# Two chained transformer layers on one core: the pipeline behind narrow attention in 34 steps for 50

**Profiler page.** How to read it: one execution, slowest core, us unless ns; L and a number is a source line. 1 busy time by engine, 2 the same in 40 slices (tenths; PEclk the granted TensorE clock), 3 DMA queues, 4 the chain that set the end, 5 groups by cost and what they waited for, 6 DMA issues and landing times. The chain is left out here.

```text
span 794.1 us, 12779 instructions
## 1 busy us (share of the span) xinstructions
PE 670.3 (84%) x4418; PEld 531.6 (67%) x4454; DVE 445.7 (56%) x971; ACT 279.7 (35%) x639; POOL 190.8 (24%) x226
## 2 busy tenths in 40 slices
PE   6579897675688999998998998488988699999993
PEld 5346554454366889887887887255555588888882
DVE  1243576667766554654653564333562367777777
ACT  3023644743415351550460442012344422222220
POOL 4011001211102340540450432111210123343421
PEclk9579998798799999999999999655998989999997
DMA  6996700000000100110110001863530001111101
GB/s 195 209 302 165 180 16 1 8 27 1 0 1 1 28 17 28 38 35 1 37 39 0 1 2 47 211 142 80 121 81 3 0 10 51 40 59 40 40 20 53
DMA packets 36892, 46.23 MB, mean 58 GB/s; under 512 B 4336, under 2 KB 28784, under 8 KB 36848
## 3 DMA queue, kind: packets, MB, share of 16 engines
q1 hardware_dynamic: 36336, 45.52, 21.5%
q10 hardware_dynamic: 512, 0.13, 0.1%
HBM read 31.81 MB, written 13.63 MB: 57 GB/s over the span
## 5 line engine op out<-in xcount | busy, mean ns | idle before, releaser
L1547 DVE TENSOR_REDUCE nmx<-pS 128x4 f32<-128x1024 f32 (+1 forms) x48 | 58.7, 1224 | 110.0 <-PE pS L520 109.9
L1278 ACT ACTIVATE pbuf<-pTO 128x1024 f32<-128x1024 f32 x48 | 49.1, 1023 | 110.5 <-PE pTO L540 110.4
L1121 POOL TENSOR_TENSOR pbuf<-pbuf,rinv 128x512 f32<-128x512 f32 x48 | 49.9, 1040 | 150.2 <-DVE rinv L1590 150.2
L1268 ACT ACTIVATE pbuf<-pS,nmax 128x128 f32<-128x128 f32 (+1 forms) x128 | 52.3, 417 | 92.5 <-DVE nmax L1584 92.4
L1127 POOL TENSOR_TENSOR rstd<-veps,mhalf 128x2 f32<-128x2 f32 x24 | 16.7, 697 | 209.7 <-DVE veps L1612 209.7
L1385 ACT ACTIVATE sg<-pS 128x512 f32<-128x512 f32 x34 | 20.3, 597 | 103.6 <-PE pTO L733 52.2
L920 PEld LDWEIGHTS pG<-wr,hid 128*128 128x128 f32 x408 | 53.3, 191 | 5.0 <-issue 2.5
L1960 DVE SCALAR_TENSOR_TENSOR X<-pG,cwe,X 128x256 f32<-128x256 f32 x136 | 56.2, 476 | 0.0
L920 PE MATMUL pG<-wr,hid 128*128 128x256 f32 x408 | 54.4, 283 | 2.2 <-DVE X L1960 2.2
L873 PE MATMUL pG<-stk,qr 128*128 128x512 f32 x192 | 51.5, 407 | 5.3 <-DVE prT L1763 3.2
L733 PE MATMUL pS<-XTr,wr 128*128 128x512 f32 x204 | 54.2, 402 | 0.0
(11 more groups left out here) (200 smaller groups left out, 1419.1 us busy)
## 6 DMA issues: line engine op xcount, KB each, us to landing
stk<-qk_stacks SPq DMA_DIRECT2D x64, 192.0 KB, 4.6
wqkv<-in_wexp SPq DMA_DIRECT2D x17, 384.0 KB, 3.0
qk_stacks<-kr SPq DMA_DIRECT2D x8, 512.0 KB, 4.6
qk_stacks<-qr SPq DMA_DIRECT2D x8, 512.0 KB, 4.1
ww<-in_wwide SPq DMA_DIRECT2D x8, 512.0 KB, 3.6
qk_stacks<-kr SPq DMA_DIRECT2D x8, 256.0 KB, 3.3
qk_stacks<-qr SPq DMA_DIRECT2D x8, 256.0 KB, 2.6
X<-in_x SPq DMA_DIRECT2D x4, 256.0 KB, 2.8
```

What stands on the lines that cost most here:

```text
L1121: pool.tensor_tensor(v, v, rinv[:, u % N_P, 0:n].unsqueeze(2).broadcast_to(list(v.shape)), ALU.mult).then_inc(normed.sem, 1)
L1268: e = act.activation(dst[:, h, :], src[:, h, :], ACT.Exp, bias=nmax[:, u % N_P, h:h + 1], accum_out=rsum[:, u % N_P, h:h + 1])
L1278: act.activation(pexp[:, n % N_E, :, :], pTT[:, :, :], ACT.Exp).then_inc(n_exp.sem, 1)
L1547: dve.reduce_max(dst, pSS[:, :, :].rearrange("p e (h k) -> p e h k", h=4 if kind == "first" else 2), AX.X, negate=True).then_inc(n_max.sem, 1)
```

**Starting point.**

| | us |
|---|---|
| median of 3 runs (797.03 to 807.71) | 799.33 |
| the profiled execution: its own time | 796.11 |
| the profiled execution: span of the profile | 794.1 |
| PE busy | 670.3 (84%) |
| PE weight loads busy | 531.6 (67%) |
| DVE busy | 445.7 (56%) |
| ACT busy | 279.7 (35%) |
| POOL busy | 190.8 (24%) |

**Reference program.**

```python
x = _layernorm(x + _L0_attn_ref(x, ...))    # 16 heads of 16, causal ("narrow attention", sub-layer 0)
x = _layernorm(x + _L0_xattn_ref(x, ...))   # kv = ctx@Wk.T+bk; sim = (x@kv)@kv.T/16
                                            # LN(sim)*gamma+beta, then softmax: the softmax itself is added (1)
x = _layernorm(x + _L0_ffn_ref(x, ...))     # x normed and rounded to 8 bits; ternary weights
                                            # silu(xq@sign(Wg).T) * (xq@sign(Wu).T) @ sign(Wd).T, 1024 wide (2)
x = _layernorm(x + _L1_attn_ref(x, ...))    # 16 query heads of 128, 4 key heads ("wide attention", 3)
x = _layernorm(x + _L1_xattn_ref(x, ...))   # narrow attention again, keys and values from a context (4)
x = _layernorm(x + _L1_ffn_ref(x, ...))     # 16 experts of 128, top 4, and a shared one (5)
```

**Patch.** Only the numbers of steps move; no operation is added, dropped or resized. `T_LAG` goes from 13 to 11 and `SH` from 15 to 9. The gated softmax and the feed-forward of a batch end at `o - SH` = 33 in place of 49. Operations that stood one or two steps after what they need now often stand in the same step on another engine (PE, then ACT, then DVE). The four feed-forward units are one step apart, not two. The projections of wide attention begin at step 61 (before: 82), its scores at 77 (before: 98). Cut to its core:

```diff
-T_LAG = 13
-SH = T_LAG + 2
+T_LAG = 11
+SH = T_LAG - 2
...
-        WIDE_AT = 67 + SH
-        WIDE_FROM = 83 + SH
-        WIDE_READY = 89 + SH
+        WIDE_AT = 52 + SH
+        WIDE_FROM = 68 + SH
+        WIDE_READY = 74 + SH
-        LAST_AT = {0: 50 + SH, 4: 20 + SH}
+        LAST_AT = {0: 34 + SH, 4: 19 + SH}
...
-            return (o - at) // 2 if 0 <= o - at < 8 and (o - at) % 2 == 0 else None
+            return o - at if 0 <= o - at < 4 else None
...
 (PE: gated_softmax, feed_forward, background, stream)
-                if o == 20:
+                if o == 19:
                     pe.wait_ge(x_done[0], b + 1)
                     transpose_batch(X[:, 2 * b:2 * b + 2, :], "x1T", b)
-                if o == 22:
+                if o == 20:
                     result(pe, "x1T", b)
-                if o == 24:
+                if o == 21:
                     result(pe, "ctx", b)
-                if o == 34:
+                if o == 26:
                     pe.wait_ge(f_step, 10 * b + 10)
-                for at, which in ((36, "gate"), (37, "up")):
+                for at, which in ((27, "gate"), (27, "up")):
-                k = f_unit(o, 39)
+                k = f_unit(o, 28)
-                if o in (43, 47):
-                    q = (o - 43) // 4
+                if o in (30, 32):
+                    q = (o - 30) // 2
-                        if o == 6 * half + 7:
+                        if o == 6 * half + 6:
                             turn_max(sub, b, half)
-                        if o == T_LAG + 6 * half + 9:
+                        if o == T_LAG + 6 * half + 7:
                             turn_out(sub, b, half)
-                    at = pair(sub, s - T_LAG - 6)
+                    at = pair(sub, s - T_LAG - 5)
...
 (ACT: gated_softmax 19, 23, 25, 28 -> 18, 20, 21, 22; silu at 37 -> 27; prT copy at 40 -> 28)
...
 (POOL: roots at 18, 26, 29, 31, 48 -> 17, 21, 23, 24, 32)
...
 (DVE: gated_softmax and feed_forward)
-                if o == 26:
+                if o == 21:
                     result(dve, "sim", b)
-                if o == 27:
+                if o == 22:
                     dve.wait_ge(x1_rstd, b + 1)
-                if o == 29:
+                if o == 23:
                     dve.wait_ge(x1_exp, b + 1)
-                if o == 30:
+                if o == 24:
                     ln_apply(1, b)
-                if o == 31:
+                if o == 24:
                     dve.wait_ge(x_done[1], b + 1)
-                if o == 32:
+                if o == 25:
                     dve.wait_ge(f_rstd, b + 1)
-                k = f_unit(o, 38)
+                k = f_unit(o, 27)
-                k = f_unit(o, 41)
+                k = f_unit(o, 28)
-                if o in (44, 48):
-                    q = (o - 44) // 4
+                if o in (30, 32):
+                    q = (o - 30) // 2
-                if o == 49:
+                if o == 33:
                     ln_apply(2, b)
-                if sub == 0 and stop > 3 and WIDE_AT < s <= WIDE_AT + QPG + 2:
-                    n = s - 1 - WIDE_AT
+                if sub == 0 and stop > 3 and WIDE_AT <= s < WIDE_AT + QPG + 2:
+                    n = s - WIDE_AT
```

More of the change, by code:

```diff
@@ L752, in background @@
                     for half in range(2):
-                        if o == 6 * half + 7:
+                        if o == 6 * half + 6:
                             turn_max(sub, b, half)
-                        if o == T_LAG + 6 * half + 9:
+                        if o == T_LAG + 6 * half + 7:
                             turn_out(sub, b, half)
-                    if o == SH + 15:
+                    if o == SH + 16:
                         for half in range(2):
@@ L1172, in background @@
                                            ALU.add).then_inc(x_biased, 1)
-                    if sub == 0 and o == 52 + SH and stop > 3:
+                    if sub == 0 and o == 36 + SH and stop > 3:
                         low_activations(0, b, xt_wide)
                     o -= SH
-                    if o == 18:
+                    if o == 17:
                         ln_root(sub, b)
-                    if sub == 4 and o == 22 and stop > 5:
+                    if sub == 4 and o == 21 and stop > 5:
                         low_activations(4, b, XTr)
                     if sub == 0 and stop > 1:
-                        if o == 26:
+                        if o == 21:
                             pool.wait_ge(x1_step, 8 * b + 3)
                             pool.tensor_tensor(xrs[:, :], xve[:, :], mhalf[:, 0:2], ALU.pow).then_inc(x1_rstd, 1)
-                        if o == 29:
+                        if o == 23:
                             ln_root(1, b)
                     if sub == 0 and stop > 2:
-                        if o == 31:
+                        if o == 24:
                             pool.wait_ge(f_step, 10 * b + 3)
                             pool.tensor_tensor(frs[:, :], fve[:, :], mhalf[:, 0:2], ALU.pow).then_inc(f_rstd, 1)
-                        if o == 48:
+                        if o == 32:
                             ln_root(2, b)
@@ L1333, in gated_softmax @@
             def gated_softmax(b, o):
-                if o == 19:
+                if o == 18:
                     if b == 0:
@@ L1340, in gated_softmax @@
                     act.activation(kvT[:, :], bank[0:L, 0:S], ACT.Identity, bias=bk[:, 0:1]).then_inc(gread[n], 1)
-                if o == 23:
+                if o == 20:
                     bank, n = full(act, "ctx", b)
                     act.activation(oT[:, :], bank[0:L, 0:S], ACT.Copy, scale=D ** -0.5).then_inc(gread[n], 1)
-                if o == 25:
+                if o == 21:
                     if b > 0:
@@ L1348, in gated_softmax @@
                     act.activation(z[:, :, :], bank[:, :].rearrange("p (t d) -> p t d", t=2), ACT.Copy).then_inc(gread[n], 1)
-                if o == 28:
+                if o == 22:
                     act.wait_ge(x1_step, 8 * b + 6)
@@ L1356, in feed_forward @@
             def feed_forward(b, o):
-                k = f_unit(o, 37)
+                k = f_unit(o, 27)
                 if k is not None:
@@ L1364, in feed_forward @@
                                    scale=finv[:, k // 2:k // 2 + 1]).then_inc(gread[n], 1)
-                k = f_unit(o, 40)
+                k = f_unit(o, 28)
                 if k is not None:
@@ L1399, in background @@
                     for half in range(2):
-                        if o == 6 * half + 9:
+                        if o == 6 * half + 7:
                             load_max(sub, b, half)
-                        if o == T_LAG + 6 * half + 8:
+                        if o == T_LAG + 6 * half + 6:
                             copy_out(sub, b, half)
@@ L1413, in background @@
                         if sub == 0 and b == 0:
-                            act.wait_ge(n_turn.sem, n_turn.done(B * PAIRS - 1))
+                            act.wait_ge(n_turn.sem, n_turn.done((B - 1) * PAIRS - 1))
                         result(act, "last", sub, b)
@@ L1422, in background @@
                     hidden_high(0, 0)
-                if sub == 0 and stop > 2 and 30 <= s < 36:
-                    sign_weights(s - 30)
+                if sub == 0 and stop > 2 and 24 <= s < 30:
+                    sign_weights(s - 24)
                 if sub == 0 and stop > 3 and 53 <= s < 58:
@@ L1667, in gated_softmax @@
                                       bkb[:, :].unsqueeze(1).broadcast_to([P, 2, L]), ALU.add).then_inc(gread[n], 1)
+                if o == 19:
+                    copy_xT(b, "x1T", b)
                 if o == 21:
-                    copy_xT(b, "x1T", b)
-                if o == 26:
                     result(dve, "sim", b)
@@ L1738, in feed_forward @@
                     dve.tensor_scalar(fsc[:, :], fsc[:, :], 127.0, None, ALU.mult).then_inc(f_step, 1)
-                if o == 33:
+                if o == 25:
                     dve.wait_ge(f_step, at + 8)
@@ L1745, in feed_forward @@
                     dve.tensor_scalar(xn[:, :, :], xn[:, :, :], -128.0, ROUND, ALU.max, ALU.add).then_inc(f_step, 1)
-                if o == 35:
+                if o == 26:
                     bank, n = full(dve, "qT", b)
@@ L1800, in background @@
                     for half in range(2):
-                        if o == 6 * half + 8:
+                        if o == 6 * half + 6:
                             copy_max(sub, b, half)
-                        if o == T_LAG + 6 * half + 10:
+                        if o == T_LAG + 6 * half + 7:
                             divide_out(sub, b, half)
                     o -= SH
+                    if o == 17:
+                        add_out(sub, b)
                     if o == 18:
-                        add_out(sub, b)
-                    if o == 19:
                         ln_apply(sub, b)
```

**Forecast.** The prediction saw no full engine, but a chain of hops that in-order engines wait out: 42 us back behind step 46, less 17 in the narrow phase, 25 net, so 799.3 becomes 774 us, between 760 and 791.

**After the run.**

| | before | after |
|---|---|---|
| median | 798.18 us (4 runs, 794.37 to 807.71) | 836.48 us (4 runs, 834.71 to 839.31) |
| ratio, 95% interval | | 1.05 (1.0443 to 1.0556) |
| span of the profiled execution | 794.1 us | 835.0 us |
| DVE busy / PE busy | 445.7 / 670.3 us | 450.8 / 679.2 us |

The account below looks back on a forecast made before the run.

Parts of the forecast that it names:

- no engine is full where the change acts: Around steps 46 to 98, 130 us: DVE busy 87.5, PE 94.8, ACT 59.9; a chain of hops in-order engines wait out.
- The first step that failed: Behind step 46: steps take 2.8 us for 2.5, so 31 steps for 52 take 87 us and give 42 back.
- The second: Narrow phase, up to step 46: takes in about 20 us of DVE's work and grows by an estimated 17 us.
- Layer 1: End of layer 1's narrow attention: hops stay one behind the other, so six steps fewer give 0 to 2 us.
- Wide attention and the experts stay: Stages outside the moved chain: wide attention and the experts were forecast to stay, with no gain or loss counted.
- The other side: Narrow phase: delayed row maxima cost what the tail gives back; 3.5 us steps leave 797 us; no separate chance given.
- A chance of 5% for a slower kernel: Whole kernel: slower 0.05, against faster by over 2% with 0.75 and within 2% 0.20.

**Why the prediction was wrong.**

**The outcome and its main cause.** The time rose from 798 to 836 us (ratio 1.05), where 774 and a gain were forecast. The cause lies in the chain behind narrow attention (gated softmax, quantisation, feed-forward units) in layer 0, a stretch that accounts for 33.2 of the 41 us between the two traces. With the hops packed into adjacent, shared steps, each engine, which issues in order, stops for the round trip of one batch over PE, ACT, DVE and POOL before it may go on with another. In layer 0 DVE had 137.3 us of work for 133.0, and 117.7 us of idle time for 88.8; PE was idle for 73.8 us in place of 49.7, and busy for 9.1 us more. The strongest evidence is a kernel with the compressed chain and with narrow attention at its old steps: 841.6 us, layer 0 264.3 us for 221.8, layer 1 unharmed at 124.4. Its units stood two steps apart, not one.

**What bounds the stage.** The prediction had it that no engine is full where the change acts, and that hops which in-order engines wait out set the pace. This holds for the part behind the last row maxima (step 46), where PE was busy for 92.5 of 127.6 us and DVE for 85.3. In the part that was to take in the moved work, steps 24 to 46, PE was busy for 40.8 of 45.5 us, at a granted clock of 1.00.

**The first step that failed: "a step that holds PE, ACT and DVE hops one after the other takes longer, by my estimate 2.8 us for 2.5, so the 31 steps take 87 us and give 42 back."** They took 118.4 us, 3.8 each, and gave 9.3 back. The 2.5 us a step of before was no property of a step. It was the price of steps in which the engines had other batches' work between two hops of the same batch. Removing the steps between also removes that slack, so the time per step rises nearly as fast as their number falls. The old schedule paid 9.8 us of DVE's time for silu and ACT's copy; the new one 38.8. PE waited 26.2 us in three waits behind step 46 for the quantised activations `xn`, the longest 14.0 us for the last batch, where no row maxima are left to fill it.

**The second: the narrow phase "takes in about 20 us of DVE's work" and "grows by an estimated 17 us".** It grew by 42.4 (steps 0 to 46: 136.6 us for 94.2). The size of DVE's part was right, 23.8 us between steps 24 and 46, but the price was set without PE's part, although the prediction saw that PE has little to spare there. PE's busy time between these steps rose by 23.2 us, with 90 more matmul records and a granted clock of 0.85 for 1.00, and only 4.7 us of it could go into idle time. The other 13.4 us of the 36.6 by which these steps grew are idle time of PE; in it are one wait for `xn`, 4.6 us, and two of the transpose of the row maxima behind DVE's values of narrow attention, 5.9 us. The time per step went from 2.1 to 3.7 us.

**Layer 1** was to gain 0 to 2 us and lost 5.8. Up to its last row maximum it took 89.4 us for 90.5; the rest, with six steps fewer, took 42.0 us for 35.1, at a granted clock of 0.72 for 0.90. "Wide attention and the experts stay" missed 4.2 us in wide attention. They lie at its start: the first maximum of its scores starts on DVE 6.0 us behind the first score matmul, before 1.5, as it now stands behind the last feed-forward result and layernorm sums of the last batch. In every kernel with the compressed chain this distance is 5.5 to 6.0 us, in every one with the old spacing 1.5 to 1.8. The experts did stay.

**The other side** was named: DVE, stopped inside a step for PE and ACT, delays the row maxima, the narrow phase grows by what the tail was to give back, and the time stays at 797 us. The narrow phase did grow by that much, 42.4 us, but 29.0 us of that are PE's own busy time, and the tail gave 9.3 in place of 42. A chance of 5% for a slower kernel had no support: nothing in the profile bounded the step time from above.

**How far each part is shown.** With all hops of the chain in shared steps, but at their old distances, the kernel took 816.2 us (ratio 1.0123, interval 1.0007 to 1.024; layer 0 18.2 us longer). With the chain compressed as well, and narrow attention old in both, layer 0 was 42.5 us longer. In this pair sharing steps explains 18.2 us and closeness the other 24.3; each figure is of one trace, and good to several us. In the whole change layer 0 lost 33.2. Neither part of the closeness can be given back alone: with the softmax and quantisation steps two apart again the kernel took 843.7 us, with the units two apart 841.9, and with the units wholly as before 862.3, since the units then stood among the packed hops of the next batch. The parts don't add. With the hops of narrow attention moved, four steps fewer behind them and everything else old, layer 0 lost 21.6 us and layer 1 22.2, yet in the whole change layer 1 lost only 5.8. With the compressed chain alone at 42.5 and both together at 33.2, the new narrow part rather seems to help the compressed chain than to add to its loss (the units, two steps apart in the first of these, changed layer 0 by 1.6 us when moved alone). Why it does stays open. Which pieces fall into the same step matters, not only how many steps there are.

**The clock** adds to it. In layer 0 the granted TensorE clock went from 0.86 to 0.78 of full speed, a mean over its two levels of 1.2 and 2.4 GHz, and PE took 181.2 us for matmuls that had taken 172.1. PE had more idle time ahead of them, 73.8 us for 49.7, with single stretches as long as the 14.0 us wait for `xn`. By the Trainium skill (TensorE: Matmul & The Clock Gate, section "HAM oscillation — how this bites in real kernels") idle stretches in a kernel can take the clock down; the trace agrees, 0.86 to 0.78.

**What to carry to other kernels.**

Leaving out steps of a software pipeline on in-order engines need not save time: here 21 steps fewer behind the last row maxima gave back 9.3 us, although 19.9 us of PE's work had moved forward. Count the hops of one item that an engine would have to sit out, and what other work stands between them. Before packing a schedule, take the waits inside it (silu 5.4 us, copy 4.4 us) as what the present distance buys, and price each merged hop by the wait that it can bring (here 3.2 us of DVE at a product behind a gate, a table load and a silu), times their number. Look at every engine in the stretch that takes the moved work in, not in the stage as a whole: PE was 90% busy there. Test one merged hop alone first; and don't add up effects of separate moves, as 42.5 us for the chain alone and 21.6 for the hops of narrow attention alone stand against 33.2 for the whole.

**What the runs showed of the hardware.**

- The order of instructions can lower the granted TensorE clock. In layer 1, where every one of these kernels does the same matmuls, PE was busy for 101.1 us at 0.81 (before), 114.0 at 0.72 (narrow hops merged, `SH` 11) and 121.0 at 0.68 (`T_LAG` and `SH` 11, nothing else). Of the 35.3 us that the last lost there, the growth of PE's busy time is 19.8. Order isn't all that moves it: a kernel whose layer 1 is that of before was traced at 0.76 and 108.1 us there. Busy time of layer 1 with the narrow hops merged:

```profile
531.35:679.15 147.80, 113.95 (x753) 72.01 (x763) 56.72 (x113) 40.83 (x54) 18.83 (x21) 0.72 0.28 71
```

- Two DVE operations that take 0.73 us took 1.67 while a POOL operation on SBUF ran beside them. Here they are in the timeline of after, followed by the first of the two by itself and by the same pair undisturbed, later in the same trace:

```profile
159.75 1.27 POOL L1133 TENSOR_TENSOR stk<-XT,stk 128x512 fp32r<-128x512 f32 x1
159.82 1.67 DVE L1618 TENSOR_SCALAR X<-X,mv,rstd 128x256 f32<-128x256 f32 x2 [0.80 <-POOL rstd L1127]
159.82 1.35 DVE L1618 TENSOR_SCALAR X<-X,mv,rstd 128x256 f32<-128x256 f32 x1 [0.80 <-POOL rstd L1127]
287.87 0.73 DVE L1618 TENSOR_SCALAR X<-X,mv,rstd 128x256 f32<-128x256 f32 x2 [0.21 <-POOL rstd L1127]
```

  The Trainium skill (SBUF — State Buffer, section "SBUF: two separate sides") says that DVE and GpSimd share a pair of ports, and that for some kinds of DVE operation the one of the two that starts first holds the pair for its whole instruction. The trace agrees: POOL's operation started first, and the first DVE operation, 0.41 us by itself, took 1.35 and ended 0.15 us behind it.
- Each change between silu and exponentials put a load of 1.28 us in front of ACT's next operation, and in a shared step DVE waits for it too: it stood 3.19 us at a product while ACT loaded and took 0.69 us for the silu. Little more than the load itself was lost: before one of them in the trace of before, at 133.35 us, ACT had ended its last operation 0.02 us earlier, and the next began 0.02 us behind it. The count hardly changed: 15 loads up to 310 us before, 17 after.
